# Gathering an edge's own row from joint tables, with ScalarE scaling after the gather

**Profile.** The page is one execution under the profiler, slowest core; times in us unless marked ns, Lnnn a source line. Parts: engine busy times, 40 slices in busy tenths (PEclk is TensorE's granted clock), DMA queues, the critical chain, the costliest instruction groups (busy, mean ns, idle before and its releaser), DMA issues. The chain is left out here.

```text
span 5507.1 us, 70078 instructions
## 1 busy us (share of the span) xinstructions
PE 2735.2 (50%) x12793; PEld 1768.7 (32%) x12793; DVE 3627.6 (66%) x13358; ACT 2229.9 (40%) x4741; POOL 3165.9 (57%) x3076
## 2 busy tenths in 40 slices
PE   0000000077787786555555888888722377771111
PEld 0000000044455554333333444444412255551111
DVE  6767655466788787555555888888656577763333
ACT  0000000055566565333334666666545466651111
POOL 5667537655554554777775333433155477766776
PEclk9755555599999999777777999999855599995555
DMA  4565131022466897666653444444345465652332
GB/s 71 99 127 106 9 9 3 16 75 77 124 169 161 145 166 146 120 123 121 117 108 96 108 110 110 113 110 107 69 127 142 127 170 167 170 160 79 90 92 74
DMA packets 944538, 593.81 MB, mean 108 GB/s; under 512 B 195727, under 2 KB 864053, under 8 KB 944424
## 3 DMA queue, kind: packets, MB, share of 16 engines
q1 hardware_dynamic: 624778, 429.98, 27.1%
q0 software_dynamic: 118400, 109.99, 13.7%
q10 hardware_dynamic: 201296, 53.20, 6.1%
HBM read 416.97 MB, written 264.73 MB: 124 GB/s over the span
## 5 line engine op out<-in xcount | busy, mean ns | idle before, releaser
L1559 POOL DMA_INDIRECT b_rows<-node_ext,b_stage x400 | 405.0, 1012 | 585.4 <-POOLq L78 461.5
L1221 POOL DMA_INDIRECT h_rows<-e_rows,h_stage x400 | 406.3, 1016 | 244.8 <-POOLq L78 110.8
L344 PE MATMUL ps_dh<-dxT,w1s 128*128 128x512 f32 x784 | 448.8, 702 | 87.3 <-PEq L78 86.8
L353 PE MATMUL ps_do<-w2s,dh 128*128 128x128 f32 x3136 | 406.2, 283 | 0.0
L1237 POOL DMA_INDIRECT node_ext<-h_outr,h_stage_add x200 | 318.8, 1594 | 132.3 <-POOLq L78 81.6
L353 PEld LDWEIGHTS ps_do<-w2s,dh 128*128 128x128 f32 x3136 | 368.8, 193 | 47.6 <-issue 47.6
L331 ACT ACTIVATE dh<-ps_dh,b1s 128x512 f32<-128x512 f32 x392 | 268.4, 686 | 196.8 <-ACTq L78 196.2
L1475 POOL DMA_INDIRECT m_xs<-x_rows,m_stage x200 | 199.2, 996 | 255.5 <-POOLq L78 205.2
L320 ACT ACTIVATE dn<-dx,db,dr 128x128 f32<-128x128 f32 x784 | 322.4, 481 | 22.9 <-ACTq L78 22.3
L545 POOL DMA_INDIRECT rec_src<-rb_moved,rb_stage x200 | 198.3, 992 | 192.4 <-POOLq L78 134.7
L1221 POOL DMA_INDIRECT h_rows<-node_ext,h_stage x200 | 199.5, 997 | 158.7 <-POOLq L78 94.9
(11 more groups left out here) (401 smaller groups left out, 9067.4 us busy)
## 6 DMA issues: line engine op xcount, KB each, us to landing
dx<-in_x SPq DMA_DIRECT2D x196, 256.0 KB
out<-dy SPq DMA_DIRECT2D x196, 256.0 KB, 2.1
node_ext<-in_x ACTq DMA_DIRECT2D x50, 1000.0 KB, 8.4
e_rows<-h_outr SPq DMA_DIRECT2D x100, 256.0 KB
h_keep<-keep_src SPq DMA_DIRECT2D x150, 128.0 KB
h_e1r<-e_rows SPq DMA_DIRECT2D x50, 256.0 KB, 4.4
h_e2r<-e_rows SPq DMA_DIRECT2D x50, 256.0 KB, 5.4
src_x<-b_normal SPq DMA_DIRECT2D x50, 256.0 KB
```

What stands on the lines that cost most here:

```text
L344: nc.tensor.matmul(ps_dh[c][:], w1s[:, c * D:(c + 1) * D], dxT[s][:], start=True, stop=True)\
L353: last = nc.tensor.matmul(ps_do[:, j * P:(j + 1) * P], dh[s][:, c, j * P:(j + 1) * P], w2s[:, c, :], start=False, stop=(j == TG - 1 and c ...
L1221: gp.indirect_dma_start(rows[s][:, j, :], None, table, bass.IndirectOffsetOnAxis(ap=stage[s][:, j:j + 1], axis=0), bounds_check=bound, oob ...
L1559: gp.indirect_dma_start(rows[par][:, k, j, :], None, node_ext[0:N], bass.IndirectOffsetOnAxis(ap=stage[par][:, k, j:j + 1], axis=0), bound ...
```

**Timings so far.**

| what | value |
|---|---|
| time before, median of 3 runs | 5518.77 us (5517.46 to 5522.13) |
| the profiled execution: time, span | 5508.79 us, 5507.1 us |
| mean stage: first to last gather issue | 4006.5 to 4339.8 us |
| convolution stage: first to last gather issue | 4368.0 to 4921.9 us |
| final stage: first to last gather issue | 4971.7 to 5473.1 us |
| busy share of the span: PE, DVE, ACT, POOL | 50%, 66%, 40%, 57% |
| granted TensorE clock in the three stages | 0.50, 0.93, 0.50 |

**Reference program.**

```python
def _L2_gnn_ref(edge_feats, src, dst):                       # "mean"
    msg = edge_feats[src]
    s = jax.ops.segment_sum(msg, dst, num_segments=n)
    cnt = jax.ops.segment_sum(ones, dst, num_segments=n)
    h_new = s / jnp.maximum(cnt, 1.0)[:, None]
    return ALPHA * edge_feats + (1.0 - ALPHA) * h_new

def gcn_conv(x, W, b, src, dst, n_nodes):                    # L3: twice, with a relu between
    s = jnp.concatenate([src, loop]); d = jnp.concatenate([dst, loop])
    norm = (dinv[s] * dinv[d])[:, None]
    return jax.ops.segment_sum((x @ W)[s] * norm, d, num_segments=n) + b

x = _layernorm(x + _L2_gnn_ref(x, src, dst), axis=-1)
x = _layernorm(x + _L3_gnn_ref(x, edge_index, ...), axis=-1)
```

**Patch.** The own rows and the sums now lie in one DRAM table (`layer_rows` holds `src_x1`, `x2_rows` and `x3s_rows` one after the other, `hidden_rows` holds `h2_src` and `h2s_rows`), and the index of an edge without a picked row points at its own row there instead of out of bounds. SyncE's loads of own rows are gone, and every gather moves 128 rows. In mean and convolution the gather lands in `got`, and ScalarE then scales all of it into `xs` by a factor that is 1 for picked rows; TensorE waits for that instead of for the gather. VectorE copies the next indices earlier, as soon as the gather that used the buffer has landed. In the mean stage ScalarE scales group g+2 before it takes the root and the norm of group g; in the convolution it scales one group ahead of the transpose. A stage between the layers works out a second index and the factors.

```diff
-        src_x1 = dram("src_x1", (EP, D))
+        layer_rows = dram("layer_rows", (3 * EP, D))
+        src_x1, x2_rows, x3s_rows = [layer_rows[n * EP:(n + 1) * EP] for n in range(3)]
...
-        h2_src = dram("h2_src", (EP, D))
-        h2s_rows = dram("h2s_rows", (EP, D))
+        hidden_rows = dram("hidden_rows", (2 * EP, D))
+        h2_src, h2s_rows = hidden_rows[0:EP], hidden_rows[EP:2 * EP]
...
-        def local_rows(act, i, s, a0_in, aff_ok, x_ok, xs, a0r, aff):
-            act.wait_ge(a0_in[s], 16 * i + 16)
-            take(act, aff_ok)
+        def put_picks(V, index, stage, b, s, staged):
+            V.tensor_copy(stage[s][:], index[:, bass.ds(b * (2 * TG) + s * TG, TG)]).then_inc(staged, 1)
+
+        def scaled_rows(act, b, s, picked, x_ok, xs, got, which):
+            act.wait_ge(picked[s], 64 * b + 64)
             for j in range(TG):
-                last = nc.scalar.activation(xs[s][:, j, :], a0r[s][:, j, :], ACT.Identity,
-                                            bias=aff[s][:, j, 1:2], scale=aff[s][:, j, 0:1])
+                last = nc.scalar.activation(xs[s][:, j, :], got[s][:, j, :], ACT.Copy,
+                                            scale=local[which][:, bass.ds(b * (2 * TG) + (s * TG + j), 1)])
             last.then_inc(x_ok, 1)
...
 # mean stage, SyncE
-                        if not isinstance(i, int):
-                            take(sp, a0_free)
-                            load_a0(i + 2, s)
...
 # mean stage, GpSimd
-                    bound = gp.to_reg(EP - 1)
-                    with gp.Fori(0, BODIES) as i:
+                    bound = gp.to_reg(2 * EP - 1)
+                    for s in range(2):
+                        take(gp, staged)
+                        picks(gp, bound, layer_rows[0:2 * EP], got, stage, picked, s)
+                    with gp.Fori(0, BODIES - 1) as i:
                         for s in range(2):
+                            gp.wait_ge(x_ok, 2 * i + (1 + s))
                             take(gp, staged)
-                            take(gp, x_ok)
-                            gp.nop().then_inc(a0_free, 1)
-                            picks(gp, bound, x2_rows, xs, stage, picked, s)
+                            picks(gp, bound, layer_rows[0:2 * EP], got, stage, picked, s)
...
 # mean stage, ScalarE
                     def both(i, o, s, nxt, more):
-                        if more > 1:
-                            local_rows(act, i + (1 + o), nxt, a0_in, aff_ok, x_ok, xs, a0r, aff)
+                        if more:
+                            act.wait_ge(turned, 2 * i + (1 + s))
+                            scaled_rows(act, i + 1, s, picked, x_ok, xs, got, 0)
                         take(act, var)
...
 # mean stage, VectorE
+                    def put_next(b, s):
+                        dve.wait_ge(picked[s], 64 * b + 64)
+                        put_picks(V, i_pick, stage, b + 1, s, staged)
...
                     def both(i, o, s, nxt, more):
+                        if more > 1:
+                            put_next(i + o, nxt)
                         take(dve, back)
...
 # mean stage, TensorE
                     def front(b, s):
-                        pe.wait_ge(picked[s], 64 * b + 64)
+                        pe.wait_ge(x_ok, 2 * b + (1 + s))
                         turn(b_s[s], xs[s]).then_inc(turned, 1)
...
 # convolution stage, ScalarE
                         if more:
-                            local_rows(act, b + 1, s, a0_in, aff_ok, x_ok, xs, a0r, aff)
+                            scaled_rows(act, b + s, 1 - s, picked, x_ok, xs, got, 1)
...
 # convolution stage, VectorE
                     def front(b, s, more):
+                        if more:
+                            dve.wait_ge(picked[s], 64 * b + 64)
+                            put_picks(V, i_pick3, stage, b + 1, s, staged)
                         dve.wait_ge(d_in[s], 48 * b + 48)
...
 # final stage, GpSimd
-                    def pick(i, s):
-                        gp.wait_ge(h2_in[s], 16 * i + 16)
+                    def pick(b, s):
                         take(gp, staged)
-                        picks(gp, bound, h2s_rows, xs, stage, picked, s)
+                        if not isinstance(b, int) or b:
+                            take(gp, xs_free)
+                        picks(gp, bound, hidden_rows, xs, stage, picked, s)
```

More of the change, by code:

```diff
@@ L188, in gnn_kernel @@
         places_put = sem(main, "places_put")
-        local = [sb(main, f"local{n}", [P, NT, 2]) for n in range(2)]
+        local = [sb(main, f"local{n}", [P, NT]) for n in range(2)]
         dx = two(sb, main, "dx", [P, TG, D])
@@ L798, in _ @@
                     nc.gpsimd.iota(entry_i[:], pattern=[[P, NT]], base=1, channel_multiplier=1)
-                    for t in (i_src, i_dst, i_out, i_pick, i_srcout, k_add, k_out, k_dst, k_pick):
+                    for t in (i_src, i_dst, i_out, i_pick, i_pick3, i_srcout, k_add, k_out, k_dst, k_pick):
                         nc.gpsimd.memset(t[:, NT:NT + 2 * TG], 0)
@@ L1896, in gnn_kernel @@
         with Phase(nc) as st:
-            t1, t2, t3, t4, vv, ve = [sb(st, f"q_t{n}", [P, NT]) for n in range(6)]
+            t1, t2, t3, t4, t5, vv, ve = [sb(st, f"q_t{n}", [P, NT]) for n in range(7)]
             root = [sb(st, f"q_root{n}", [P, NT]) for n in range(2)]
@@ L1913, in _ @@
                     V.nop().then_inc(q_var, 1)
-                    ch.link(V.tensor_scalar(t4[:], t2[:], float(NONE + 1), None, ALU.mult))
+                    V.tensor_scalar(t5[:], t2[:], -1.0, 1.0, ALU.mult, ALU.add)
+                    ch.link(V.tensor_tensor(t4[:], t1[:], t2[:], ALU.mult))
+                    ch.link(V.scalar_tensor_tensor(out=t4[:], in0=t5[:], scalar=float(EP), in1=t4[:], op0=ALU.mult,
+                                                   op1=ALU.add))
                     V.scalar_tensor_tensor(out=i_pick[:, 0:NT], in0=place, scalar=-1.0, in1=t4[:],
+                                           op0=ALU.add, op1=ALU.add)
+                    ch.link(V.scalar_tensor_tensor(out=t4[:], in0=t5[:], scalar=float(EP), in1=t4[:], op0=ALU.mult,
+                                                   op1=ALU.add))
+                    V.scalar_tensor_tensor(out=i_pick3[:, 0:NT], in0=place, scalar=-1.0, in1=t4[:],
                                            op0=ALU.add, op1=ALU.add)
@@ L1920, in _ @@
                     V.tensor_tensor(i_srcout[:, 0:NT], t1[:], t3[:], ALU.add)
-                    for n in range(2):
-                        ch.link(V.memset(local[n][:, :, 1], 0.0))
                     take(dve, q_root)
                     for n in range(2):
-                        ch.link(V.reciprocal(local[n][:, :, 0], root[n][:]))
+                        ch.link(V.reciprocal(local[n][:], root[n][:]))
+                        ch.link(V.tensor_tensor(local[n][:], local[n][:], t2[:], ALU.mult))
+                        ch.link(V.tensor_tensor(local[n][:], local[n][:], t5[:], ALU.add))
                     ch.close()
@@ L1937, in gnn_kernel @@
         with Phase(nc) as st:
-            a0r, xs, x2r, y, outr = [two(sb, st, n, [P, TG, D]) for n in ("m_a0r", "m_xs", "m_x2r", "m_y", "m_outr")]
-            aff = two(sb, st, "m_aff", [P, TG, 2])
+            got, xs, x2r, y, outr = [two(sb, st, n, [P, TG, D]) for n in ("m_got", "m_xs", "m_x2r", "m_y", "m_outr")]
             stage = two(sb, st, "m_stage", [P, TG], I32)
@@ L1946, in gnn_kernel @@
             b_s, b_r = two(pb, st, "m_bs"), two(pb, st, "m_br")
-            a0_in, d_in, picked, x3_st = [two(sem, st, f"m_{n}") for n in ("a0_in", "d_in", "picked", "x3_st")]
-            (aff_ok, x_ok, staged, a0_free, d_free2, turned, scanned, back, var, std, affine, x3_ok) = [
-                sem(st, f"m_{n}") for n in ("aff_ok", "x_ok", "staged", "a0_free", "d_free", "turned", "scanned",
+            d_in, picked, x3_st = [two(sem, st, f"m_{n}") for n in ("d_in", "picked", "x3_st")]
+            (x_ok, staged, d_free2, turned, scanned, back, var, std, affine, x3_ok) = [
+                sem(st, f"m_{n}") for n in ("x_ok", "staged", "d_free", "turned", "scanned",
                                             "back", "var", "std", "affine", "x3_ok")]
@@ L1981, in both @@
                         sp.dma_start(rows_of(x3s_rows, i, s), outr[s][:]).then_inc(x3_st[s], 16)
-                    skewed(sp, (0, 1), first, both, peel=2)
+                    skewed(sp, (0, 1), lambda s: None, both, peel=2)
                     for s in range(2):
@@ L2011, in both, with first @@
                         norm_rows(act, outr, y, rr, bb, s).then_inc(x3_ok, 1)
-                    skewed(act, (0, 1), lambda s: local_rows(act, 1, s, a0_in, aff_ok, x_ok, xs, a0r, aff), both,
-                           peel=2)
+                    def first(_):
+                        for s in range(2):
+                            scaled_rows(act, 0, s, picked, x_ok, xs, got, 0)
+                    skewed(act, (0, 1), first, both, peel=2)
                 @block.vector
```

(67 more changed lines are left out.)

31 lines of the change are left out of this document (3 added, 28 removed).

**Effect.** Run time went down by 1.1%.

The changed kernel takes 5451.67 us (median of 4 runs, 5448.85 to 5463.56); the kernel before took 5518.11 us beside it. The ratio is 0.9885, with a 95% interval from 0.9867 to 0.9902, so 54 to 73 us less. The two profiled executions, one of each kernel, have spans of 5507.1 and 5450.1 us, 57.0 us apart.

What follows compares the result with a forecast made beforehand. The prediction took a ring of dependent steps to bound the mean stage and GpSimd nearly to bound the convolution; 40 us less in the mean stage and 8 in the convolution gave -48 us, 5471 us, range 5430 to 5508.

Steps and rivals of the forecast that it cites:

- a ring over two groups: Mean stage before: transposes, add, index copy, scaling, gather issues and landing limit it, about 13.3 us for two groups.
- issues: Mean stage after the change: GpSimd issuing a group's gathers takes 4.9 us.
- landing: Mean stage: from the last gather issue's end to its next reader takes 2.4 us, as before the change.
- The new period: Mean stage after the change: 17.6 us for three groups, 5.9 us a group, against a GpSimd floor of 5.2.
- Copy to issue: Mean stage after the change: from index copy to gather issue takes about 0.9 us.
- scaling with handover: Mean stage after the change: ScalarE's scaling behind the landing takes 1.65 us and the handover 0.3 us.
- transposes until the add: Mean stage after the change: both transposes until the add take 2.2 us.
- add to the next index copy: Mean stage after the change: 5.2 us pass from the add until VectorE reaches the next index copy.
- a ring over three groups: Mean stage after the change: 12.4 us from index copy to add plus 5.2 us to the next copy, 17.6 us.
- its 6.67 us for the period before: Mean stage before: 200 gather issues span 333 us, taken as 6.67 us a group.
- The strongest other way: Mean stage: full gathers land late, some 4 us more each; over 7 us a group, kernel 5535 us; slower 0.07.
- Convolution and final stage: Convolution, nearly bound by GpSimd, saves 8 us through earlier index copy; final stage, issues back to back, keeps its time.

**Why the prediction was right.**

- **The measured outcome and its main cause.** The kernel became 66 us faster (5518 to 5452 us), of which the profiled pair shows 57.0. The mean stage fell from 333.3 to 284.6 us, 48.7 us. It was a ring of dependent steps over two groups of 13.6 us with no engine saturated, and the change shortened it to 11.5 us. Two parts of the change did it, nearly independent of each other. Copying the next gather's indices ahead of VectorE's add is worth 19 to 22 us: put into the kernel before by itself, it took the stage to 311.0 us; taken out of the changed kernel, it left 303.4. The rest, gathering every row, scaling afterwards and no loads of own rows, is worth 26 to 30 us; no run takes these three apart.
- **The form of the stage.** The prediction said that the stage closes on a ring over two groups through transposes, add, index copy, scaling, issues and landing, 13.3 us. The measured steps are 13.58 us, about twice the period of 6.82, and the add waited for the transposes 51.3 us in 240 us. That step held.
- **The new period.** It forecast 5.9 us a group, and the middle of the stage has 5.76. Copy to issue took 1.02 us (0.9 forecast), issues 4.96 (4.9), landing 1.85 (2.4), scaling with handover 1.33 (1.95), transposes until the add 2.64 (2.2), add to the next index copy 5.49 (5.2): 17.29 us against 17.55 (the prediction rounds to 17.6). Two terms were 1.2 us too long together and the others 0.9 too short, so that the near sum is partly luck. The scaling is shorter since a scale alone needs 386 ns for each 128x128 tile, where scale and bias from columns needed 479. The Trainium skill, "ScalarE: Activation LUTs", section "What ACT_TABLE_LOAD costs", states 186 ns plus 0.833 ns an element and about 93 ns for each operand that points to a column; its figures give an estimate of 386 and 479 ns, and the trace agrees with both.
- **How the ring closes.** The prediction closed a ring over three groups, in which the add waits for the transposes and the next index copy comes 5.2 us after the add. That isn't what limits the changed kernel: its add starts 0.40 us later than the transposes allow and waited for them 1.0 us in 240 us. VectorE's own step, with the root from ScalarE in it, limits: with one more VectorE operation in each step, after which the next one starts 0.61 us later, the period became 6.21 us, so the step takes 5.60 of the 5.76. The ring through the gather is close behind: less the 0.40 us it is 11.13 us over two groups, 5.57 a group. That the forecast period came near is luck in this respect too.
- **The term that was mis-sized.** The prediction took 48 us off the kernel, where the profiled pair shows 57.0 and the medians 66. It gave 40 us to the mean stage and it was 48.7; the further 9 us between the pair and the medians lie in no stage of the traces. Of the 8.7 us, its sum for three groups (17.6 against 17.29) accounts for 5 us. The rest is mostly in its 6.67 us for the period before: it divided 333 us by 50 groups, but from first to last issue that span holds 49 periods and the 4.0 us of three more issues, which makes the period 6.72 us over the whole stage. Within the sum the landing was wrong by its mechanism: the prediction kept it at 2.4 us and let the own rows move from one queue to the other with no effect. Without SyncE's loads beside it, landing took 1.85 us (1.72 with the index copy late). With SyncE's 256 KB loads added back to the changed kernel, unread, the stage took 300.2 us when they stood ahead of the scan's small load, nearly all of the 15.6 us more because the scan waited for the small load; behind it, it took 294.2 us, with a landing of 2.80 us. With the index copy late in both kernels, the shorter landing is worth about 18 us and the shorter scaling about 10 us of the 30 that the rest of the change gives, as estimated from the lengths of the steps in the two traces.
- **The strongest other way did not happen.** The fear was that gathers of 128 rows land late. They landed earlier: 1.85 us after the last issue's end, where gathers of picked rows alone landed 2.44 us after it beside the loads of own rows. With the early copy alone, those gathers landed after 1.4 to 1.6 us when the own-row load was issued at least 0.4 us behind them, and after 2.1 to 2.8 us when it was issued 0.35 to 0.6 us before the last issue's end. So the transfers beside the gather went with a larger difference in landing than the rows in it. The Trainium skill, "DMA: Bandwidth & Descriptors", section "Anatomy of one DMA — SWDGE (gpsimd) path", puts a fixed cost of about 2 us on each such DMA, most of it the wait for completion; by its fit a gather of 64 KB is estimated at 2.15 us. The landings of 1.4 to 2.8 us seen here, counted from the end of the issue to the next reader's start, lie around that. Issues stayed at 998 ns (996 before).
- **Convolution and final stage.** Forecast 8 us less and no change; measured 8.2 and 0.5 us less. In the convolution GpSimd issues eight indirect DMAs a group almost without a pause, so mainly its waits could go: those before the gathers fell from 133.8 to 114.5 us, while the scatters beside them became 8.8 us longer in sum (205.4 to 214.2) and took part of it back. This split is read from the two traces alone; no run tests it.
- **ScalarE's order.** The change puts the scaling of the group two ahead in front of the root and norm. With the scaling moved behind the norm the stage took 490.8 us and the kernel 5666 us (one execution): the early place is needed, it isn't where the gain comes from.

**What to carry to other kernels.**

Where no engine is saturated, list the steps of the ring from start to start until they sum to a whole number of periods, and look for the idle time behind which the next step waits, since the sum comes out for a path that isn't the limit too. Then each change is priced by the steps it takes out, divided by the groups that the ring spans, until the next limit: here VectorE's own step. Ask first how early the small operation stands that lets the next transfer start: here moving a copy of 0.17 us ahead of an add was worth about 20 us. And count a load that nobody waits for as a cost to the transfers that are waited for: here it was 10 to 16 us, and its place in the queue decided which transfer paid.

**What the runs showed of the hardware.**

Software DMA queue in the mean stage, before (3990 to 4340 us) and after (4008 to 4290 us): packets, MB, share of 16 engines.

```profile
q0 software_dynamic: 6312, 2.82, 4.2%
```

```profile
q0 software_dynamic: 6272, 12.86, 20.2%
```

The number of packets of an indirect gather does not follow the rows that it moves: about 32 for each, with 447 bytes in a packet before and 2050 after. GpSimd's time to issue one doesn't either (996 and 998 ns). What grew is the engines' share, from 37 to about 145 ns a packet (share times 16 engines times the window, over the packets).

How long the last gather of a group took to land (end of its issue to the next reader's start) went with what SyncE had issued just before. In one trace it was 1.4 to 1.6 us where the 256 KB load of own rows was issued at least 0.4 us after that end, and 2.1 to 2.8 us where it was issued 0.35 to 0.6 us before it, a 256 KB store standing about 1 us ahead of the load each time. With such a load added by itself, 1.5 us before that end, it was 2.80 us, and without it 1.85 us. It did not go by the mean traffic: 2.44 us at 143 GB/s in the kernel before, 1.85 us at 159 GB/s in the changed one.
